# Rotary step of the query and key projections: normalize and rotate on VectorE from PSUM in per-head instructions, the closing add on GpSimd

## The chip, the cores and the metric

The kernel runs on one NeuronCore of a Trainium2 chip. Five engines work from queues of their own and meet at semaphores: TensorE (PE), VectorE (DVE), ScalarE (ACT), GpSimd (POOL) and SyncE (SP), which here issues most of the DMAs. SBUF and PSUM are the core's two on-chip memories; matmuls write PSUM, and GpSimd's work here reads and writes SBUF alone. The metric is the device time of one execution in microseconds (us), and the median of several runs is compared.

## What is computed

Four layers are chained on a batch of 32 sequences of 32 tokens with 512 features: a long convolution with a gated feed-forward network, attention over a paged cache with a mixture of experts, two low-rank layers, and a second gated network. The change lies in the attention's projections. Cut to them, the reference is:

```python
q = einsum('bsd,ed->bse', x, Wq).reshape(bsz, seqlen, HQ, D)     # HQ = 32 heads of D = 128
k = einsum('bsd,ed->bse', x, Wk).reshape(bsz, seqlen, HK, D)     # HK = 8
v = einsum('bsd,ed->bse', x, Wv).reshape(bsz, seqlen, HK, D)
def _rmsnorm(t, w):
    var = jnp.mean(t * t, axis=-1, keepdims=True)
    return t * jax.lax.rsqrt(var + EPS) * w
q, k = _rmsnorm(q, q_norm_w), _rmsnorm(k, k_norm_w)
def _rope(t, pos):
    cos, sin = jnp.cos(freqs)[:, :, None, :], jnp.sin(freqs)[:, :, None, :]
    t1, t2 = (t[..., :D // 2], t[..., D // 2:])
    return jnp.concatenate([t1 * cos - t2 * sin, t2 * cos + t1 * sin], axis=-1)
q, k = _rope(q, pos), _rope(k, pos)
```

So each head of 128 numbers is divided by its root mean square, weighted, and rotated: the result is the head times a cosine table plus the head with its halves exchanged times a signed sine table. The kernel folds the norm's weights into both tables ahead of this stage.

## The kernel before, in words

`project_phase` makes queries, keys and values. The 1024 tokens are 8 tiles (`TT`) of 128. The output columns are 12 groups of 512, four heads each (`REP` = 4): 8 groups of queries, 2 of keys, 2 of values. One step is one group's tile; 80 steps (`NQ`) are rotated, and the 16 of the values (`NV`) are only copied out. `rotary_steps` runs the same 80 steps on every engine, in a loop that is partly unrolled.

Each step has these parts; n is its number, and u = n mod 2 picks one of two buffers.

- PE, `project`: 12 matmuls (4 slices of the features, three passes of split float32: L114, L115, L116) of 128x512 into one of `ACC` = 4 accumulators `q_acc`. It waits for the weights at a group's first tile, and for VectorE to have read the accumulator of four steps ago (`normed`).
- ACT: squares `q_acc` into `q_sq` (L939), and later takes the root of the mean (L948, `q_rt`).
- DVE: sums the squares per head (L995, `q_ss`), inverts the root (L999, `q_rs`), multiplies the accumulator by it into `q_qn` (L1003), and makes `q_qs`, the exchanged halves times the sine table, in two instructions of 128x256 (L1010). A step later it adds `q_qc` and `q_qs` into `q_qr` (L988).
- POOL: `q_qc` = `q_qn` times the cosine table (L900).
- PE, `transpose`: four 128x128 transposes of `q_qr` into `q_tp` (L1040), two steps behind the projection, so between project(n) and project(n+1) stands transpose(n-2).
- ACT, `evacuate`: copies `q_tp` to `q_st` (L931), three steps behind. SP stores `q_st` to memory (L873).

Beside that, on tiles 1 to 4 of each group the next group's weights are split: ACT makes the high part of one slice (L924, `q_wh`), POOL the low part (L892, `q_wl`). SP loads the raw weights of a later group at tile 1. The order on each engine is the order of the code; nothing reorders it.

After the 80 steps PE goes on with the values' steps, with the last transposes between the first of them; ACT copies the values out (L961, `q_vs`). Then the attention phase begins.

Of the kernel before, what the change touches and what calls it, by code (L numbers as in the profile page):

```python
# [808 lines left out]
def project_phase(nc, d, g, cache):  # L809


    xh, xl = g["xh"], g["xl"]
    W = REP * D
# [3 lines left out]
    NV = V_GROUPS * TT  # L817
    ACC = 4
    with ExitStack() as ctx:
# [4 lines left out]
        sq = c.sb("q_sq", [P, REP, D])  # L824
        ss, rt, rs = ([c.sb(f"q_{x}{n}", [P, REP]) for n in range(2)] for x in ("ss", "rt", "rs"))
        qn, qc, qs, qr = ([c.sb(f"q_{x}{n}", [P, REP, D]) for n in range(2)] for x in ("qn", "qc", "qs", "qr"))
        st = [c.sb(f"q_st{n}", [P, BPT, REP, S]) for n in range(2)]
# [8 lines left out]
        w_hi, w_ready = c.sem("qkv_w_hi"), c.sem("qkv_w_ready")  # L836
        done, squared, summed, rooted, inverse, normed, cosed, sined, rotated, turned, staged, eps_set, v_staged = (
            c.sem(f"qkv_{n}") for n in ("done", "squared", "summed", "rooted", "inverse", "normed", "cosed", "sined",
                                        "rotated", "turned", "staged", "eps_set", "v_staged"))
        stored = [c.sem(f"qkv_stored{n}") for n in range(2)]  # L840
# [15 lines left out]
        with nc.Block() as block:  # L856
# [31 lines left out]
            @block.gpsimd  # L888
            def _(pool):
                def low_part(grp, slot, k):  # L890
                    pool.wait_ge(w_hi, grp * KT + k + 1)
                    nc.gpsimd.tensor_tensor(wl[slot][:, k], raw[slot][:, k], f32(wh[slot][:, k]), ALU.subtract).then_inc(w_ready, 1)  # L892

                def step(grp, slot, tile, n, table):
                    u = tile % 2
                    pool.wait_ge(normed, n + 1)
                    if not early(n, 2):
                        pool.wait_ge(rotated, n - 1)
                    tab = g["rope_c"][:, table, tile, :].rearrange("p (o n) -> p o n", o=1).to_broadcast([P, REP, D])
                    nc.gpsimd.tensor_tensor(qc[u][:], qn[u][:], tab, ALU.mult).then_inc(cosed, 1)  # L900
                    k = weight_piece(grp, tile)
                    if k is not None:
                        low_part(grp + 1, 1 - slot, k)

                for k in range(KT):
                    low_part(0, 0, k)
                cache.take_rows(pool, 0, 0)
                for j in range(VCH):
                    cache.load_values(0, j)
                rotary_steps(pool, step)  # L910
                for k in range(KT):
                    low_part(n_groups - 1, 1, k)

            @block.scalar
            def _(act):
# [18 lines left out]
                def step(grp, slot, tile, n, table):  # L934
                    u = tile % 2
                    act.wait_ge(done, n + 1)
                    if not early(n, 1):
                        act.wait_ge(summed, n)
                    nc.scalar.activation(sq[:], acc[tile % ACC][:], ACT.Square).then_inc(squared, 1)  # L939
                    if not early(n, 3):  # L940
                        evacuate(n - 3, 1 - u)
                    k = weight_piece(grp, tile)
                    if k is not None:
                        high_part(grp + 1, 1 - slot, k)
                    act.wait_ge(summed, n + 1)
                    if not early(n, 2):
                        act.wait_ge(inverse, n - 1)
                    nc.scalar.activation(rt[u][:], ss[u][:], ACT.Sqrt, bias=eps[:], scale=1.0 / D).then_inc(rooted, 1)  # L948

                for k in range(KT):  # L950
                    high_part(0, 0, k)
                rotary_steps(act, step)
                for n in range(NQ - 3, NQ):
                    evacuate(n, n % 2)
# [9 lines left out]
            def _(dve):  # L964
# [17 lines left out]

                def add(n, u):
                    dve.wait_ge(cosed, n + 1)
                    dve.wait_ge(sined, 2 * n + 2)
                    if not early(n, 2):
                        dve.wait_ge(turned, n - 1)
                    nc.vector.tensor_tensor(qr[u][:], qc[u][:], qs[u][:], ALU.add).then_inc(rotated, 1)  # L988

                def step(grp, slot, tile, n, table):  # L990
                    u = tile % 2
                    dve.wait_ge(squared, n + 1)
                    if not early(n, 2):
                        dve.wait_ge(rooted, n - 1)
                    nc.vector.reduce_sum(ss[u][:], sq[:], AX_X).then_inc(summed, 1)  # L995
                    if not early(n, 1):
                        add(n - 1, 1 - u)
                    dve.wait_ge(rooted, n + 1)
                    nc.vector.reciprocal(rs[u][:], rt[u][:]).then_inc(inverse, 1)  # L999
                    dve.wait_ge(inverse, n + 1)  # L1000
                    if not early(n, 2):
                        dve.wait_ge(cosed, n - 1)
                    nc.vector.tensor_tensor(qn[u][:], acc[tile % ACC][:], rs[u][:].rearrange("p (r o) -> p r o", o=1).to_broadcast([P, REP, D]),  # L1003
                                            ALU.mult).then_inc(normed, 1)
                    dve.wait_ge(normed, n + 1)
                    if not early(n, 2):
                        dve.wait_ge(rotated, n - 1)
                    for half in range(2):
                        tab = g["rope_s"][:, table, tile, half * hd:(half + 1) * hd].rearrange("p (o n) -> p o n", o=1).to_broadcast([P, REP, hd])
                        nc.vector.tensor_tensor(qs[u][:, :, half * hd:(half + 1) * hd], qn[u][:, :, (1 - half) * hd:(2 - half) * hd],  # L1010
                                                tab, ALU.mult).then_inc(sined, 1)

                rotary_steps(dve, step)
                add(NQ - 1, 1)

            @block.tensor
            def _(pe):
# [25 lines left out]
                def step(grp, slot, tile, n, table):  # L1043
                    project(grp, slot, tile, n)
                    if not early(n, 2):
                        transpose(n - 2, tile % 2)

                rotary_steps(pe, step)
                for n in range(NQ, NQ + NV):
                    project(n // TT, (n // TT) % 2, n % TT, n)  # L1050
                    if n < NQ + 2:
                        transpose(n - 2, n % 2)

# [1086 lines left out]
```

## Time and profile before

| what | value |
|---|---|
| median of 3 runs | 1972.92 us (1969.94 to 1973.67) |
| span of the profiled execution | 1968.5 us |
| projections, first to last matmul | 309.5 to 688.1 us of the span |
| DVE busy over the span | 66% |
| PE busy over the span | 87% |

The times file lists the runs' times and no separate time for the profiled execution, so its span is all that is known of it; it is 4.4 us under the median of the runs, and the working of the sum is done in span. The profile gives each engine's instructions with start and duration, what an engine's idle time ended with, and the clock that TensorE was granted (1.00 is full speed). A busy share over the whole span is a mean over stages with different limits, so one stage is read by itself.

### The profile page before, as it was taken

What the parts mean: (1) busy time and instruction counts of PE and PEld (TensorE: products, weight loads), DVE (VectorE), ACT (ScalarE), POOL (GpSimd) and SP (SyncE); (2) the same over time, 40 slices, a digit from 0 to 9 for tenths busy, and PEclk for the clock granted to TensorE, in tenths of its full rate; (3) what the DMA queues carried; (4) which work ended last, traced back from release to release, by engine and by line L of the source; (5) the groups of instructions that cost most, each with busy time, mean ns of one, the idle gap of its engine ahead of it and who ended that gap; (6) DMA issues with size and microseconds to landing.
All of it is one profiled execution on the core that took longest, in us unless ns stands there. A gap on an engine that the chain in (4) does not pass through costs nothing. (4 is left out here: it accounts for less than half of the span.)

```text
span 1968.5 us, 35047 instructions
## 1 busy us (share of the span) xinstructions
PE 1714.6 (87%) x9858; PEld 1426.3 (72%) x9858; DVE 1306.8 (66%) x3397; ACT 809.0 (41%) x1772; POOL 822.9 (42%) x936
## 2 busy tenths in 40 slices
PE   0699886888888979999999999999889994759988
PEld 0688774666666769899999999988768872547777
DVE  7244445999999168777887788778535542654573
ACT  1111113333333257777777777777501111532110
POOL 1012125555555146666666666666432213551000
PEclk9899998999999989999999999999989997879999
DMA  2511245232323267777778877787354426950112
GB/s 102 194 54 53 73 152 172 88 104 85 107 86 107 102 196 244 250 256 253 238 240 252 257 247 238 250 255 242 102 153 144 133 88 252 349 171 19 56 51 91
DMA packets 217598, 319.98 MB, mean 163 GB/s; under 512 B 20195, under 2 KB 160131, under 8 KB 215236
## 3 DMA queue, kind: packets, MB, share of 16 engines
q1 hardware_dynamic: 196628, 244.02, 37.9%
q0 software_dynamic: 20912, 75.25, 11.8%
q8 instruction: 29, 0.48, 0.1%
q14 instruction: 29, 0.24, 0.0%
HBM read 265.11 MB, written 54.08 MB: 162 GB/s over the span
## 5 line engine op out<-in xcount | busy, mean ns | idle before, releaser
L1201 POOL TENSOR_SCALAR a_pn<-a_pr,a_rc 128x544 f32<-128x544 f32 x256 | 183.8, 718 | 249.2 <-DVE a_rc L1324 249.1
L1376 PE MATMUL a_oo<-a_ptm,a_vb 128*128 128x128 f32 x2048 | 269.8, 275 | 0.9 <-ACT a_ob L1227 0.9
L1376 PEld LDWEIGHTS a_oo<-a_ptm,a_vb 128*128 128x128 f32 x2048 | 253.1, 191 | 1.3 <-issue 1.2
L1246 ACT ACTIVATE a_pr<-a_sm,a_mx 128x544 f32<-128x544 f32 x256 | 189.7, 741 | 11.4 <-DVE a_mx L1313 10.7
L1313 DVE CUSTOM_DVE_ANT_0 a_sm<-a_sc,a_mask 128x544 f32<-128x544 f32 x256 | 182.5, 713 | 14.5 <-issue 9.5
L900 POOL TENSOR_TENSOR q_qc<-q_qn,rope 128x512 f32<-128x512 f32 x80 | 121.9, 1524 | 153.0 <-DVE q_qn L1003 153.0
L114 PE MATMUL a_sc<-a_kh,a_qh 128*128 128x256 f32 (+1 forms) x512 | 170.5, 333 | 14.1 <-DVE a_kl L1283 13.0
L1283 DVE TENSOR_TENSOR a_kl<-a_kb,a_kh 128x384 fp32r<-128x384 f32 x256 | 172.6, 674 | 0.0
L1362 PE MATMUL a_tpm<-ident_sb,a_pn 128*128 128x128 f32 x1024 | 168.9, 288 | 2.8 <-POOL a_pn L1201 2.8
L114 PE MATMUL q_acc<-q_wh,xh 128*128 128x512 f32 x384 | 159.5, 415 | 9.3 <-POOL q_wl L892 9.3
L1236 ACT ACTIVATE a_kh<-a_kb 128x512 fp32r<-128x512 f32 x256 | 160.3, 626 | 2.6 <-PEq L856 2.6
L1089 POOL DMA_INDIRECT a_vb<-in_v_rows,a_vidx x128 | 147.9, 1156 | 24.8 <-issue 20.7
L116 PE MATMUL q_acc<-q_wh,xl 128*128 128x512 f32 x384 | 152.9, 398 | 0.0
L115 PE MATMUL q_acc<-q_wl,xh 128*128 128x512 f32 x384 | 152.7, 398 | 0.0
L1227 ACT ACTIVATE a_ob<-a_oo 128x128 f32<-128x128 f32 x256 | 70.9, 277 | 196.8 <-PE a_oo L1377 196.8
L1221 ACT ACTIVATE a_ptm<-a_tpm 128x512 f32<-128x512 f32 x256 | 150.1, 586 | 2.6 <-PE a_tpn L1363 2.6
L1010 DVE TENSOR_TENSOR q_qs<-q_qn,rope 128x256 f32<-128x256 f32 x160 | 148.5, 969 | 2.7
L115 PE MATMUL a_sc<-a_kl,a_qh 128*128 128x256 f32 (+1 forms) x512 | 148.3, 290 | 0.0
L116 PE MATMUL a_sc<-a_kh,a_ql 128*128 128x256 f32 (+1 forms) x512 | 148.0, 289 | 0.0
L1362 PEld LDWEIGHTS a_tpm<-ident_sb,a_pn 128*128 128x128 f32 x1024 | 108.2, 142 | 34.1 <-POOL a_pn L1201 3.5
L1185 POOL TENSOR_TENSOR a_kl<-a_kb,a_kh 128x128 fp32r<-128x128 f32 x256 | 115.4, 451 | 36.9 <-ACT a_kh L1236 36.8
L1324 DVE RECIPROCAL a_rc<-a_den 128x1 f32<-128x1 f32 x256 | 42.0, 164 | 131.5 <-ACT a_pr L1246 131.5
(295 smaller groups left out, 4091.1 us busy)
## 6 DMA issues: line engine op xcount, KB each, us to landing
a_kb<-in_kT_pages SPq DMA_DIRECT2D x512, 128.0 KB, 3.6
qk_scr<-q_st SPq DMA_DIRECT2D x80, 256.0 KB, 2.3
a_qk<-qk_scr SPq DMA_DIRECT2D x32, 640.0 KB, 6.5
gu_raw<-in_w_gu SPq DMA_DIRECT2D x33, 512.0 KB, 3.6
o_scr<-a_ob SPq DMA_DIRECT2D x32, 512.0 KB, 6.3
wo_o<-o_scr SPq DMA_DIRECT2D x8, 2048.0 KB, 8.5
e_raw<-in_w_e SPq DMA_DIRECT2D x30, 512.0 KB, 6.0
q_raw<-in_w_qkv SPq DMA_DIRECT2D x12, 1024.0 KB, 5.4
```

The costliest lines, as they stand in the source:

```text
L114: nc.tensor.matmul(out, w_hi, x_hi, start=start, stop=False)
L115: nc.tensor.matmul(out, w_hi, x_lo, start=False, stop=False)
L116: return nc.tensor.matmul(out, w_lo, x_hi, start=False, stop=stop)
L1010: nc.vector.tensor_tensor(qs[u][:, :, half * hd:(half + 1) * hd], qn[u][:, :, (1 - half) * hd:(2 - half) * hd], tab, ALU.mult).then_inc(si ...
L1201: nc.gpsimd.tensor_scalar(pn[v][:], pr[v][:], rc[:, v:v + 1], 1.0, ALU.mult, ALU.mult).then_inc(normed, 1)
L1221: nc.scalar.activation(ptm[q][:], tpm[q % 2][:], ACT.Copy).then_inc(moved_m, 1)
L1236: nc.scalar.activation(pages(kh[v], 0, NPP), kb[slot][:, :, h, :], ACT.Copy).then_inc(high, 1)
L1246: nc.scalar.activation(pr[v][:], sm[v][:], ACT.Exp, bias=mx[:, v:v + 1], scale=-1.0, accum_out=den[:, v:v + 1]).then_inc(exped, 1)
L1283: nc.vector.tensor_tensor(pages(kl[v], TOP, NPP), kb[slot][:, TOP:, h, :], f32(pages(kh[v], TOP, NPP)), ALU.subtract).then_inc(low, 1)
L1313: nc.vector.tensor_tensor_reduce(out=sm[v][:], in0=sc[v][:, SCORES], in1=mask[s][:], scale=-ATT_SCALE, scalar=3e38, op0=ALU.add, op1=ALU.m ...
L1362: nc.tensor.transpose(tpm[v][:, j, :], pn[v][:, j * P:(j + 1) * P], g["ident"][:])
L1376: nc.tensor.matmul(oo[:, v, :], vb[s][:, j, h * D:(h + 1) * D], ptm[u % 4][:, j, :], start=j == 0, stop=False)
```

## The change

VectorE no longer makes the normalized head `q_qn`. For each of the four heads one instruction multiplies the head in PSUM by its inverse root (one number per partition) and by the cosine table, into `q_qc`; another does the same with the halves exchanged by a reversed access pattern and with the sine table, into `q_qs`. That is eight SCALAR_TENSOR_TENSOR instructions of 128x128 in place of one of 128x512 and two of 128x256. They stand one step later than before: DVE's step n sums the squares of n, then inverts the root of n-1 and rotates n-1. The sum of `q_qc` and `q_qs` moves from DVE to POOL, which no longer multiplies. `q_sq` has two buffers. The transposes are three steps behind (`LAG`), the copies out four. On POOL a weight slice now stands ahead of the step's add; on ACT the copy out stands after the root. PE waits with its accumulators for `rotated` in place of `normed`, and with its transposes for POOL's `added`.

```diff
-                    pool.wait_ge(normed, n + 1)
-                    nc.gpsimd.tensor_tensor(qc[u][:], qn[u][:], tab, ALU.mult).then_inc(cosed, 1)
                     k = weight_piece(grp, tile)
                     if k is not None:
                         low_part(grp + 1, 1 - slot, k)
+                    pool.wait_ge(rotated, n + 1)
+                    if not early(n, 2):
+                        pool.wait_ge(turned, n - 1)
+                    nc.gpsimd.tensor_tensor(qr[u][:], qc[u][:], qs[u][:], ALU.add).then_inc(added, 1)
...
-                    nc.scalar.activation(sq[:], acc[tile % ACC][:], ACT.Square).then_inc(squared, 1)
-                    if not early(n, 3):
-                        evacuate(n - 3, 1 - u)
+                    nc.scalar.activation(sq[u][:], acc[tile % ACC][:], ACT.Square).then_inc(squared, 1)
...
                     nc.scalar.activation(rt[u][:], ss[u][:], ACT.Sqrt, bias=eps[:], scale=1.0 / D).then_inc(rooted, 1)
+                    if not early(n, LAG + 1):
+                        evacuate(n - (LAG + 1), u)
...
+                def exchanged(psum, r):
+
+                    whole = psum[:, r, :]
+                    return bass.AP(tensor=whole.tensor, offset=whole.offset + hd, ap=[whole.ap[0], [-hd, 2], [1, hd]])
+
+                def rotate(tile, n, table):
+                    u = tile % 2
+                    a = acc[tile % ACC]
+                    dve.wait_ge(rooted, n + 1)
+                    nc.vector.reciprocal(rs[u][:], rt[u][:]).then_inc(inverse, 1)
+                    dve.wait_ge(inverse, n + 1)
                     if not early(n, 2):
-                        dve.wait_ge(turned, n - 1)
-                    nc.vector.tensor_tensor(qr[u][:], qc[u][:], qs[u][:], ALU.add).then_inc(rotated, 1)
+                        dve.wait_ge(added, n - 1)
+                    for r in range(REP):
+                        nc.vector.scalar_tensor_tensor(qc[u][:, r, :], a[:, r, :], rs[u][:, r:r + 1], g["rope_c"][:, table, tile, :], ALU.mult, ALU.mult)
+                    for r in range(REP):
+                        last = nc.vector.scalar_tensor_tensor(qs[u][:, r, :].rearrange("p (t x) -> p t x", t=2), exchanged(a, r), rs[u][:, r:r + 1],
+                                                              g["rope_s"][:, table, tile, :].rearrange("p (t x) -> p t x", t=2), ALU.mult, ALU.mult)
+                    last.then_inc(rotated, 1)
...
-                            pe.wait_ge(normed, n - ACC + 1)
+                            pe.wait_ge(rotated, n - ACC + 1)
...
-                    pe.wait_ge(rotated, n + 1)
+                    pe.wait_ge(added, n + 1)
...
-                    if not early(n, 2):
-                        transpose(n - 2, tile % 2)
+                    if not early(n, LAG):
+                        transpose(n - LAG, (tile - LAG) % 2)
```

On VectorE one step in the unrolled part reads so before; the semaphores waited for stand in brackets:

```order
L995 TENSOR_REDUCE q_ss<-q_sq 128x4 [waits qkv_rooted,qkv_squared]
L988 TENSOR_TENSOR q_qr<-q_qc,q_qs 128x512 [waits qkv_turned,qkv_sined,qkv_cosed]
L999 RECIPROCAL q_rs<-q_rt 128x4 [waits qkv_rooted]
L1003 TENSOR_TENSOR q_qn<-q_acc,q_rs 128x512 [waits qkv_cosed,qkv_inverse]
L1010 TENSOR_TENSOR q_qs<-q_qn,rope 128x4x64 [waits qkv_rotated,qkv_normed]
L1010 TENSOR_TENSOR q_qs<-q_qn,rope 128x4x64
```

And so after, where L999 and L1001 are the cosine and the sine products of the step before:

```order
L1010 TENSOR_REDUCE q_ss<-q_sq 128x4 [waits qkv_rooted,qkv_squared]
L994 RECIPROCAL q_rs<-q_rt 128x4 [waits qkv_rooted]
L999 SCALAR_TENSOR_TENSOR q_qc<-q_acc,q_rs,rope 128x128 [waits qkv_added,qkv_inverse]
L999 SCALAR_TENSOR_TENSOR q_qc<-q_acc,q_rs,rope 128x128 x3
L1001 SCALAR_TENSOR_TENSOR q_qs<-q_acc,q_rs,rope 128x128 x4
```

Three instructions that read two SBUF tensors are gone from the step, seven of the eight new ones wait for nothing, and the closing add no longer stands between the sum and the reciprocal. On GpSimd, in the second half of a group's tiles and the slices before it, the queue before is:

```order
L892 TENSOR_TENSOR q_wl<-q_raw,q_wh 128x512 [waits qkv_w_hi]
L900 TENSOR_TENSOR q_qc<-q_qn,rope 128x512 [waits qkv_rotated,qkv_normed]
L892 TENSOR_TENSOR q_wl<-q_raw,q_wh 128x512 [waits qkv_w_hi]
L900 TENSOR_TENSOR q_qc<-q_qn,rope 128x512 [waits qkv_rotated,qkv_normed] x3
```

and after:

```order
L905 TENSOR_TENSOR q_qr<-q_qc,q_qs 128x512 [waits qkv_turned,qkv_rotated]
L895 TENSOR_TENSOR q_wl<-q_raw,q_wh 128x512 [waits qkv_w_hi]
L905 TENSOR_TENSOR q_qr<-q_qc,q_qs 128x512 [waits qkv_turned,qkv_rotated]
L895 TENSOR_TENSOR q_wl<-q_raw,q_wh 128x512 [waits qkv_w_hi]
L905 TENSOR_TENSOR q_qr<-q_qc,q_qs 128x512 [waits qkv_turned,qkv_rotated] x4
```

GpSimd keeps one 128x512 instruction for each step and one for each slice; what moved is that the step's own instruction comes behind the slice and waits for the eight products.

## Rows read from the trace of the kernel before

**Rows 1.** Busy time by stretch: projections, values, two of attention.

```profile
core 0: us, PE busy (x) PEld busy (x) DVE busy (x) ACT busy (x) POOL busy (x), PEclk, DMA share, GB/s
350.00:640.00 290.00, 241.37 (x1118) 179.50 (x1119) 285.24 (x420) 109.39 (x246) 158.11 (x106) 1.00 0.30 96
650.00:689.00 39.00, 38.49 (x165) 30.65 (x164) 0.00 (x0) 11.22 (x20) 5.06 (x4) 1.00 0.28 108
900.00:1100.00 200.00, 199.67 (x1516) 180.37 (x1515) 160.58 (x669) 145.39 (x362) 128.45 (x190) 1.00 0.78 248
```

**Rows 2.** Groups by line, projections (309.5 to 648): busy, mean ns | idle before.

```profile
L1010 DVE TENSOR_TENSOR q_qs<-q_qn,rope 128x256 f32<-128x256 f32 x160 | 148.5, 969 | 2.7
L1040 PE MATMUL q_tp<-ident_sb,q_qr 128*128 128x128 f32 x316 | 51.8, 287 | 54.9 <-DVE q_qr L988 54.9
```

**Rows 3.** Timeline of one step: start us, us, engine line.

```profile
400.53 0.17 DVE L999 RECIPROCAL q_rs<-q_rt 128x4 f32<-128x4 f32 x1
400.73 0.69 DVE L1003 TENSOR_TENSOR q_qn<-q_acc,q_rs 128x512 f32<-128x512 f32 x1
401.07 0.47 PE L114 MATMUL q_acc<-q_wh,xh 128*128 128x512 f32 x1
...
403.24 0.67 DVE L995 TENSOR_REDUCE q_ss<-q_sq 128x4 f32<-128x512 f32 x1
...
403.72 0.40 PE L116 MATMUL q_acc<-q_wh,xl 128*128 128x512 f32 x1
403.84 1.18 DVE L988 TENSOR_TENSOR q_qr<-q_qc,q_qs 128x512 f32<-128x512 f32 x1
...
405.07 0.66 PE L1040 MATMUL q_tp<-ident_sb,q_qr 128*128 128x128 f32 x4 [0.95 <-DVE q_qr L988]
```

**Rows 4.** Timeline, PE and ACT near the start and the end of the 80 steps.

```profile
314.67 0.40 PE L114 MATMUL q_acc<-q_wh,xh 128*128 128x512 f32 x1
...
321.57 0.48 PE L114 MATMUL q_acc<-q_wh,xh 128*128 128x512 f32 x1
...
645.56 0.48 PE L114 MATMUL q_acc<-q_wh,xh 128*128 128x512 f32 x1
...
648.64 0.66 PE L1040 MATMUL q_tp<-ident_sb,q_qr 128*128 128x128 f32 x4
649.05 0.48 PE L114 MATMUL q_acc<-q_wh,xh 128*128 128x512 f32 x1
649.33 0.60 ACT L931 ACTIVATE q_st<-q_tp 128x512 f32<-128x512 f32 x1 [2.35 <-PE q_tp L1040]
...
649.83 2.18 ACT L924 ACTIVATE q_wh<-q_raw 128x512 fp32r<-128x512 f32 x4
```

**Rows 5.** Each line's instructions: duration ns min/median/max, first and last start.

```profile
L988 DVE TENSOR_TENSOR q_qr<-q_qc,q_qs x80: 673/932/1177, 320.4 to 647.9; 128x512 f32<-128x512 f32 x80
L1010 DVE TENSOR_TENSOR q_qs<-q_qn,rope x160: 424/966/1524, 318.0 to 646.3; 128x256 f32<-128x256 f32 x160
L900 POOL TENSOR_TENSOR q_qc<-q_qn,rope x80: 1430/1527/1536, 318.1 to 646.0; 128x512 f32<-128x512 f32 x80
L892 POOL TENSOR_TENSOR q_wl<-q_raw,q_wh x48: 1265/1463/1477, 304.6 to 654.3; 128x512 fp32r<-128x512 f32 x48
```

**Rows 6.** Timeline of attention, DVE, two instructions in succession.

```profile
901.01 0.29 DVE L1300 TENSOR_TENSOR a_ql<-a_qk,a_qh 128x128 fp32r<-128x128 f32 x1
901.22 0.18 DVE L1301 TENSOR_TENSOR a_kl<-a_qk,a_kh 128x32 fp32r<-128x32 f32 x1
```

**Rows 7.** By line as in rows 5: instructions that read PSUM.

```profile
L1892 DVE SCALAR_TENSOR_TENSOR resid<-l_acc,vectors,resid x8: 739/742/745, 1780.1 to 1787.0; 128x512 f32<-128x512 f32 x8
L573 DVE SCALAR_TENSOR_TENSOR rope<-f_acc,vectors,rope x11: 1282/1284/1286, 113.6 to 222.4; 128x1024 f32<-128x1024 f32 x11
L1313 DVE CUSTOM_DVE_ANT_0 a_sm<-a_sc,a_mask x256: 701/712/726, 700.9 to 1410.6; 128x544 f32<-128x544 f32 x128
```

**Rows 8.** Timeline, gated network: one of L573's eleven, and GpSimd's work under it.

```profile
211.68 1.28 DVE L573 SCALAR_TENSOR_TENSOR rope<-f_acc,vectors,rope 128x1024 f32<-128x1024 f32 x1 [5.63 <-ACT rope L542]
...
212.13 3.00 POOL L472 TENSOR_TENSOR d_lo<-d_raw,d_hi 128x512 fp32r<-128x512 f32 x2 [7.98 <-ACT d_hi L468]
```

More of the change, by code:

```diff
@@ L818, in project_phase @@
     ACC = 4
+    LAG = 3
     with ExitStack() as ctx:
@@ L823, in project_phase @@
         wl = [c.sb(f"q_wl{n}", [P, KT, W], F32R) for n in range(2)]
-        sq = c.sb("q_sq", [P, REP, D])
+        sq = [c.sb(f"q_sq{n}", [P, REP, D]) for n in range(2)]
         ss, rt, rs = ([c.sb(f"q_{x}{n}", [P, REP]) for n in range(2)] for x in ("ss", "rt", "rs"))
-        qn, qc, qs, qr = ([c.sb(f"q_{x}{n}", [P, REP, D]) for n in range(2)] for x in ("qn", "qc", "qs", "qr"))
+        qc, qs, qr = ([c.sb(f"q_{x}{n}", [P, REP, D]) for n in range(2)] for x in ("qc", "qs", "qr"))
         st = [c.sb(f"q_st{n}", [P, BPT, REP, S]) for n in range(2)]
@@ L836, in project_phase @@
         w_hi, w_ready = c.sem("qkv_w_hi"), c.sem("qkv_w_ready")
-        done, squared, summed, rooted, inverse, normed, cosed, sined, rotated, turned, staged, eps_set, v_staged = (
-            c.sem(f"qkv_{n}") for n in ("done", "squared", "summed", "rooted", "inverse", "normed", "cosed", "sined",
-                                        "rotated", "turned", "staged", "eps_set", "v_staged"))
+        done, squared, summed, rooted, inverse, rotated, added, turned, staged, eps_set, v_staged = (
+            c.sem(f"qkv_{n}") for n in ("done", "squared", "summed", "rooted", "inverse",
+                                        "rotated", "added", "turned", "staged", "eps_set", "v_staged"))
         stored = [c.sem(f"qkv_stored{n}") for n in range(2)]
@@ L895, in step @@
                     u = tile % 2
-                    pool.wait_ge(normed, n + 1)
-                    if not early(n, 2):
-                        pool.wait_ge(rotated, n - 1)
-                    tab = g["rope_c"][:, table, tile, :].rearrange("p (o n) -> p o n", o=1).to_broadcast([P, REP, D])
-                    nc.gpsimd.tensor_tensor(qc[u][:], qn[u][:], tab, ALU.mult).then_inc(cosed, 1)
                     k = weight_piece(grp, tile)
@@ L936, in step @@
                     act.wait_ge(done, n + 1)
-                    if not early(n, 1):
-                        act.wait_ge(summed, n)
-                    nc.scalar.activation(sq[:], acc[tile % ACC][:], ACT.Square).then_inc(squared, 1)
-                    if not early(n, 3):
-                        evacuate(n - 3, 1 - u)
+                    if not early(n, 2):
+                        act.wait_ge(summed, n - 1)
+                    nc.scalar.activation(sq[u][:], acc[tile % ACC][:], ACT.Square).then_inc(squared, 1)
                     k = weight_piece(grp, tile)
@@ L952, in _ @@
                 rotary_steps(act, step)
-                for n in range(NQ - 3, NQ):
+                for n in range(NQ - (LAG + 1), NQ):
                     evacuate(n, n % 2)
@@ L994, in step @@
                         dve.wait_ge(rooted, n - 1)
-                    nc.vector.reduce_sum(ss[u][:], sq[:], AX_X).then_inc(summed, 1)
+                    nc.vector.reduce_sum(ss[u][:], sq[u][:], AX_X).then_inc(summed, 1)
                     if not early(n, 1):
[L997 to L1011, printed above, removed]
+                        before = table if tile else (1 if isinstance(grp, int) and grp > HK else 0)
+                        rotate((tile - 1) % TT, n - 1, before)
                 rotary_steps(dve, step)
-                add(NQ - 1, 1)
+                rotate(TT - 1, NQ - 1, 1)
             @block.tensor
@@ L1044, in step @@
                     project(grp, slot, tile, n)
-                    if not early(n, 2):
-                        transpose(n - 2, tile % 2)
+                    if not early(n, LAG):
+                        transpose(n - LAG, (tile - LAG) % 2)
                 rotary_steps(pe, step)
@@ L1050, in _ @@
                     project(n // TT, (n // TT) % 2, n % TT, n)
-                    if n < NQ + 2:
-                        transpose(n - 2, n % 2)
+                    if n < NQ + LAG:
+                        transpose(n - LAG, (n - LAG) % 2)
 class CacheLoads:
```

3 lines of the change are left out of this document (removed).

## The prediction

> **What bounds the kernel now.** I read the busy times by stretch first, since the 66% of VectorE over the whole span mixes stages. In the 290 us of the rotated steps VectorE is busy for 285.24 us, 98%, at a TensorE clock of 1.00; TensorE's 241.37 us leave gaps, ScalarE and GpSimd are at 38% and 55% [rows 1]. Then the groups by line: TensorE's idle time of 54.9 us in the stage ends with VectorE's add L988, ahead of the transposes [rows 2]. The timeline of one step shows why. VectorE has no gap in which it waits: sum at 403.24, add at 403.84, and so on, while TensorE ends its twelve matmuls and stands until 405.07 for the add [rows 3]. So this stage goes at VectorE's pace. From project(3) at 321.57 to project(81) at 645.56 are 78 steps: 4.154 us each [rows 4].
>
> Part of that pace is GpSimd's doing. L1010 takes 0.424 us at least and 0.966 in the median, L988 0.673 and 0.932 [rows 5]. Both read two SBUF tensors, and the longer ones lie beside a GpSimd instruction of about 1.5 us. After the rotated steps VectorE does nothing in this phase, and TensorE is busy for 38.49 of 39 us [rows 1], so what the 80 steps save is not taken back there.
>
> **VectorE after.** The step keeps the sum, which hands over after 0.60 us (403.24 to 403.84), and the reciprocal, after 0.20 us (400.53 to 400.73) [rows 3]. It loses L1003 (0.69 us) [rows 3], two L1010 (0.97 each on the mean) [rows 2] and L988 (0.93 in the median) [rows 5], and gains eight SCALAR_TENSOR_TENSOR of 128x128 with PSUM, a scalar per partition and a table in SBUF. That very form stands in the trace at 512 columns, 0.742 us, and at 1024, 1.284 us [rows 7]: 1.06 ns a column, so by estimate 0.742 - 384 x 0.00106 = 0.335 us at 128.
>
> A duration is not what an instruction costs its queue. L1300, 128x128 with two SBUF tensors, lasts 0.29 us, but the next starts 0.21 us after it [rows 6]; neither has to wait, and seven of the eight new ones don't either. The floor for one product is therefore 0.21 us. The new form lasts 0.045 us longer than L1300; if all of that holds up the queue, it is 0.26 us, which I take, because I can't tell from the rows which end of the instruction the scalar lengthens. The ceiling is 0.335 us, no overlap at all. The step comes to 0.60 + 0.20 + 8 x 0.26 = 2.88 us, between 2.48 and 3.48.
>
> Here a rule of the notes speaks against the change. The Trainium skill, "VectorE: DVE Perf Modes", section "The DRAIN you can't avoid", says that each VectorE instruction waits for the pipe to empty, whether semaphores stand between or not, and advises few instructions. Read as no overlap, it makes the step 3.48 us, a rival below; L1300's 0.21 us against 0.29 [rows 6] disagrees with that reading.
>
> The reversed halves cost nothing by my reading: L1010 runs over the same stretches of 64 numbers and its fastest is 0.424 us for 256 columns [rows 5], and 0.424 - 0.29 for the 128 further columns against L1300 is 1.05 ns each, the plain rate.
>
> **TensorE after.** It is then the slower one. In rows 3 its first matmul starts at 401.07 and the twelfth at 403.72, 2.65 us; one more start-to-start distance of 2.65/11 = 0.24 us and it could go on at 403.96. The four transposes take 0.41 us, from 648.64 to the next projection at 649.05 [rows 4]. So a step without waiting is 2.65 + 0.24 + 0.41 = 3.30 us; within its twelve the usual distance is nearer 0.233 (the first after a transpose is longer), so I take 3.29. A step without transposes is 12 x 0.233 = 2.80 us. The busy clock does not fall for it: where TensorE is busy for 199.67 of 200 us it is granted 1.00 as well [rows 1].
>
> **Who else could hold it.** GpSimd: the add is a 128x512 with two SBUF tensors like L900, 1.53 us, and a slice is 1.46 us [rows 5]. Both together are 2.99 us on four tiles of eight, under 3.29. The slice now stands ahead of the step's add, but it needs only ScalarE's high part, made right after the square, and the add waits for VectorE's products one step later, so the slice fills time in which GpSimd would wait. Products(n-3) end about 3.6 us after the end of project(n-2) (0.65 for the square, 2.88, a tail), the add at 5.1; TensorE wants it at the end of project(n), 6.6. The cover is 1.4 us; were it gone, TensorE would wait for the rest. VectorE's own new wait, for the add of two steps ago, has behind it all eight products: 4.1 us pass from the end of those products, and 2.99 at most are needed. The accumulator of n-4 is free 6.2 us before it is wanted. ScalarE does the same work in another order, 110 us in 290 [rows 1]. SP's store of the copied tile has two steps, 6.6 us, to land; it is behind the weights at most once in a group.
>
> **Where the ends come from.** The first projection, at the half clock, runs from 309.5 (the table of times before) to 314.67 [rows 4] and is not changed: 5.1 us. Two more without transposes: 5.6. Then project(3) to project(82) with one transpose step each: 80 x 3.29 = 263.2. Thirteen of the values' projections: 36.4. One wait is added: the last copy out is one projection later, and behind it on ScalarE stand the last four high parts (2.18 us) [rows 4] and the first copy of values. 0.60 + 2.18 + 0.60 + 0.15 for hand-overs is 3.5 us against one projection of 2.80 that may go ahead: 0.7 us of stall. The sum is 311.0 us. Before, it is 649.05 + 14 x 2.80 - 309.5 = 378.8 us [rows 4]. The difference is 67.8 us; the later stages move up unchanged. From the span: 1968.5 - 67.8 = 1900.7, and with the 4.4 us by which the median stands above that span, **1905 us**.
>
> **Rivals.**
> - VectorE stays the bound because the products don't overlap (the notes' rule above). For: no row shows this form twice in succession. Against: rows 6. With 0.335 us a product and 0.06 of hand-over the step is 3.54 us, so 80 x 0.25 = 20 us are lost: **1925 us**. It decides above (3.29 - 0.80)/8 = 0.31 us a product.
> - Slower than before: GpSimd shuts VectorE out of SBUF during its instructions, now with eight products a step in its way. For: L1010's 0.424 becomes up to 1.524, L988's 0.673 up to 1.177, beside GpSimd [rows 5]. Worked out as full exclusion of the products: 8 x 0.26 + 2.99 = 5.07 us on half of the tiles, 2.08 + 1.53 = 3.61 on the others, a mean of 4.34 against 4.154: 15 us slower, **1988 us**. It turns slower once more than 1.27 us of waiting (4.154 - 2.88) fall on a step. Against: L573 has the operands of the new form, spreads over 1282 to 1286 ns in eleven, and one of them lies under GpSimd's two instructions from 212.13 [rows 8]; L1313, PSUM and one SBUF tensor too, stays within 701 to 726 in 256 [rows 7].
> - The lags don't cover and TensorE waits for the add in the steps with weight slices, half a microsecond in 40 of them: 20 us, the same time as the first rival, but with TensorE's idle time ended by GpSimd.
> - The change does nothing, since something later absorbs it. In the rows nothing between the stages runs to a fixed time.
>
> **Chances.** The forecast 0.72, VectorE or the add still in the way by up to 20 us 0.20, part-exclusion that leaves 20 to 65 us of loss 0.03, full exclusion 0.04, no change 0.01. The range holds the first two: down to 1899, for a span with no stall and the fastest run; up to 1930. A difference of less than 0.2%, 4 us, is about what a measurement of this kernel can't tell from none: faster 0.95, same 0.01, slower 0.04.
>
> **What would show it.** In the profile after, the products' start-to-start distance should be 0.21 to 0.26 us, and their duration near 0.335 with little spread even beside GpSimd. VectorE's busy share of the stage should fall below 90%, with idle time ended by ScalarE's square, which TensorE paces; TensorE should start a projection each 3.29 us, with next to no idle time ahead of the transposes. The forecast is wrong if a product costs its queue over 0.31 us, if products spread to 1 us and more, or if TensorE's idle time ends with the add on GpSimd.

## The result and the profile after

| | before | after |
|---|---|---|
| median | 1971.43 us (1966.53 to 1973.67) | 1899.4 us (1895.9 to 1902.51) |
| ratio | | 0.9635, 95% interval 0.9616 to 0.9654 |
| span of the profiled execution | 1968.5 us | 1899.6 us |
| projections, start of the first and of the last matmul | 309.5 and 688.1 us | 311.9 and 618.2 us |
| length of that stretch | 378.6 us | 306.3 us |

The forecast was 1905 us, in a range from 1899 to 1930. The time fell by 72.0 us in the medians, and the projections became 72.3 us shorter, so the stage explains all of it. The two spans differ by only 68.9 us: in the profiled execution after, the first weights landed later, ScalarE's first high part started at 306.17 in place of 303.84 and the stage with it 2.3 us later, which nothing in the change touches, and what follows the stage took about 1 us more.

The busy times by stretch of the changed kernel, in the middle of the 80 rotated steps (to be read against rows 1; the columns are the same):

```profile
350.00:550.00 200.00, 200.00 (x992) 164.16 (x991) 181.40 (x620) 100.84 (x215) 119.72 (x94) 1.00 0.39 124
```

TensorE is busy for 200.00 of 200 us, at full clock; VectorE's share fell from 98% to 91%. The groups by line from 309.5 to 580 us, VectorE's four and TensorE's transposes (rows 2 has the transposes' 54.9 us of idle time before; now there is none):

```profile
L999 DVE SCALAR_TENSOR_TENSOR q_qc<-q_acc,q_rs,rope 128x128 f32<-128x128 f32 x320 | 90.1, 344 | 3.1
L1001 DVE SCALAR_TENSOR_TENSOR q_qs<-q_acc,q_rs,rope 128x128 f32<-128x128 f32 x320 | 89.4, 342 | 0.0
L1010 DVE TENSOR_REDUCE q_ss<-q_sq 128x4 f32<-128x512 f32 x80 | 54.8, 685 | 36.5 <-ACT q_sq L941 36.4
L994 DVE RECIPROCAL q_rs<-q_rt 128x4 f32<-128x4 f32 x80 | 13.4, 167 | 0.0
...
L1042 PE MATMUL q_tp<-ident_sb,q_qr 128*128 128x128 f32 x316 | 47.4, 273 | 0.0
```

VectorE now waits for ScalarE's square before its sum, 36.4 us in all. Of these 14.7 lie ahead of the very first sum, where the kernel before waits as long; behind it the wait is about 0.26 us in nearly every step. The square in turn waits for TensorE: the order of waiting is turned round. The timeline of one step, which answers to rows 3:

```profile
400.16 0.48 PE L114 MATMUL q_acc<-q_wh,xh 128*128 128x512 f32 x1
400.44 1.29 POOL L905 TENSOR_TENSOR q_qr<-q_qc,q_qs 128x512 f32<-128x512 f32 x1 [1.94 <-PE q_tp L1042]
...
400.63 0.69 DVE L1010 TENSOR_REDUCE q_ss<-q_sq 128x4 f32<-128x512 f32 x1 [0.27 <-ACT q_sq L941]
...
401.24 0.17 DVE L994 RECIPROCAL q_rs<-q_rt 128x4 f32<-128x4 f32 x1
...
401.44 1.13 DVE L999 SCALAR_TENSOR_TENSOR q_qc<-q_acc,q_rs,rope 128x128 f32<-128x128 f32 x4
...
401.69 1.29 POOL L895 TENSOR_TENSOR q_wl<-q_raw,q_wh 128x512 fp32r<-128x512 f32 x1
...
402.48 1.12 DVE L1001 SCALAR_TENSOR_TENSOR q_qs<-q_acc,q_rs,rope 128x128 f32<-128x128 f32 x4
...
403.03 0.60 PE L1042 MATMUL q_tp<-ident_sb,q_qr 128*128 128x128 f32 x4
...
403.39 0.48 PE L114 MATMUL q_acc<-q_wh,xh 128*128 128x512 f32 x1
```

The reader should take three numbers from it. Four cosine products start at 401.44 and the sine products at 402.48: 1.04 / 4 = 0.26 us a product. TensorE starts a projection at 400.16 and the next at 403.39: 3.23 us a step, 0.36 of it the transposes. GpSimd's slice at 401.69 runs right under the products, and they don't stretch. (The page puts GpSimd's wait at 400.44 down to the transposes. By the code the add at that place needs those of an earlier step, and VectorE's products end at 400.37; of several semaphores the profile names what ended last.)

The spread of each line's instructions, minimum, median and maximum, to be read against rows 5:

```profile
L999 DVE SCALAR_TENSOR_TENSOR q_qc<-q_acc,q_rs,rope x320: 340/344/352, 321.5 to 575.9; 128x128 f32<-128x128 f32 x160
L1001 DVE SCALAR_TENSOR_TENSOR q_qs<-q_acc,q_rs,rope x320: 339/343/344, 322.5 to 576.9; 128x128 f32<-128x128 f32 x160
L905 POOL TENSOR_TENSOR q_qr<-q_qc,q_qs x80: 1278/1292/1295, 323.7 to 577.3; 128x512 f32<-128x512 f32 x80
L895 POOL TENSOR_TENSOR q_wl<-q_raw,q_wh x48: 1262/1292/1312, 306.9 to 586.4; 128x512 fp32r<-128x512 f32 x48
```

640 products lie within 339 and 352 ns, where L1010 of the kernel before ran from 424 to 1524. GpSimd's instructions became shorter too, from 1.53 and 1.46 us to 1.29.

### The profile page after: what moved, and what is told of

Its sections match the earlier page's. It is cut to its first block and busy times, and to the rows that moved or that the text cites. A ratio compares the mean times of both kernels' runs of the same rounds, so it can differ in the third digit from the quotient of the medians.

```text
span 1899.6 us, 35160 instructions
## 1 busy us (share of the span) xinstructions
PE 1697.2 (89%) x9858; PEld 1433.4 (75%) x9858; DVE 1216.2 (64%) x3717; ACT 814.6 (43%) x1772; POOL 797.9 (42%) x936
## 5 line engine op out<-in xcount | busy, mean ns | idle before, releaser
L905 POOL TENSOR_TENSOR q_qr<-q_qc,q_qs 128x512 f32<-128x512 f32 x80 | 103.3, 1291 | 107.4 <-PE q_tp L1042 76.9
L1379 PE MATMUL a_oo<-a_ptn,a_vn 32*128 32x128 f32 x512 | 124.1, 322 | 0.0
```

## The experiments

My theory had four parts: VectorE's queue was the bound at 4.15 us a step; a product costs the queue 0.26 us, so that its step falls under TensorE's; the products don't collide with GpSimd because they read one tensor in PSUM; and the lags cover the longer chain. The rivals were that VectorE still sets the pace, that collisions decide, and that lags are either the whole gain or only a cushion. Each run below is compared with the kernel before on the same chip; "stretch" is from the start of the first projection matmul to the start of the last.

### Does a product cost the queue 0.26 us, and only without a wait?

Run serial_products:

```diff
+                        nc.vector.scalar_tensor_tensor(qc[u][:, r, :], a[:, r, :], rs[u][:, r:r + 1], ...).then_inc(product, 1)
+                        dve.wait_ge(product, n * 7 + (r + 1))
...
+                        if r < REP - 1:
+                            last.then_inc(product, 1)
+                            dve.wait_ge(product, n * 7 + (REP + r + 1))
```

> The changed kernel, but each of the eight products waits for the one ahead of it. My theory: a product costs VectorE's queue 0.26 us only because the next starts under its tail; with a wait it costs its 0.343 us and a hand-over of 0.03, so the step is 0.80 + 8 x 0.37 = 3.78 us, over TensorE's 3.24, VectorE is the bound again and the stage is 80 x 0.54 = 43 us longer: 1942 us. Rival (the products never overlapped, waits are free): no difference, 1899 us.

Measured: 1948.39 us, ratio 0.989 (0.987 to 0.991), 6 us more than expected; the stretch is 355.3 us, 49 more than in the changed kernel. Its timeline on VectorE:

```profile
401.82 0.68 DVE L1015 TENSOR_REDUCE q_ss<-q_sq 128x4 f32<-128x512 f32 x1
402.42 0.17 DVE L995 RECIPROCAL q_rs<-q_rt 128x4 f32<-128x4 f32 x1
402.62 1.51 DVE L1000 SCALAR_TENSOR_TENSOR q_qc<-q_acc,q_rs,rope 128x128 f32<-128x128 f32 x4
404.16 1.51 DVE L1003 SCALAR_TENSOR_TENSOR q_qs<-q_acc,q_rs,rope 128x128 f32<-128x128 f32 x4
405.59 0.68 DVE L1015 TENSOR_REDUCE q_ss<-q_sq 128x4 f32<-128x512 f32 x1
```

Four products take 1.54 us in place of 1.04, and the step is 3.77 us, as worked out (3.78). So the same arithmetic is worth 80 x (3.77 - 3.23) = 43 us more or less by the semaphores between independent instructions. The other 6 us of the 49 are not in that step. The profile has 5.8 us in which a sum of VectorE starts late with no releaser that it can name, more than half of it here:

```profile
438.85 0.69 DVE L1015 TENSOR_REDUCE q_ss<-q_sq 128x4 f32<-128x512 f32 x1 [3.04 <-issue]
```

What those stops are, and whether the added waits bring them about, stays open. The first rival of the prediction was possible in size and did not hold, since nothing waits between the products of the changed kernel. The Trainium skill, "VectorE: DVE Perf Modes", section "The DRAIN you can't avoid", says that leaving semaphores out of a chain does not skip the emptying of the pipe, so that a semaphore costs nothing extra. Here they cost 0.125 us each (1.54 - 1.04, over four), and the measurement decides. The section also says that a next instruction that is not "held" starts earlier; with this the trace agrees, as the products of the changed kernel last 0.344 us and start 0.26 apart. The prediction read the section without that sentence.

### Is TensorE the bound, and how much room has VectorE?

Run one_more_product and run three_more_products, with k = 1 and k = 3:

```diff
+                    for r in range(k):
+                        last = nc.vector.scalar_tensor_tensor(spare[:, r, :], a[:, r, :], rs[u][:, r:r + 1], g["rope_c"][:, table, tile, :], ALU.mult, ALU.mult)
                     last.then_inc(rotated, 1)
```

> The changed kernel with a ninth product in each step, written to a buffer that nobody reads. My theory: VectorE's step is 0.80 + 9 x 0.26 = 3.14 us, still under TensorE's 3.24: no difference, 1899 us, and VectorE's idle time shrinks by 0.26 us a step. Rival (VectorE still sets the pace): 80 x 0.26 = 21 us more, 1920 us.

> The changed kernel with three more products in each step, written to a buffer that nobody reads. My theory: VectorE's step is 0.80 + 11 x 0.26 = 3.66 us, over TensorE's 3.24, so 80 x 0.42 = 34 us more: 1933 us. Rival (VectorE sets the pace already): 80 x 0.78 = 62 us more, 1961 us. If a product cost its queue 0.34 us the step would be 4.5 us: 2000 us.

Measured: one more, 1899.62 us, ratio 0.9645 (0.9629 to 0.9661), a stretch of 306.1 us; three more, 1930.27 us, ratio 0.9798 (0.9776 to 0.982), 339.5 us. The busy times by stretch of both, one more first:

```profile
350.00:550.00 200.00, 200.00 (x991) 164.23 (x990) 196.69 (x682) 100.83 (x216) 118.72 (x93) 1.00 0.39 123
```

```profile
350.00:550.00 200.00, 187.99 (x878) 140.94 (x879) 197.83 (x713) 86.61 (x190) 105.05 (x83) 1.00 0.35 109
```

80 instructions more on VectorE cost nothing, since TensorE stays busy for 200 of 200 us; 240 more cost 33 us of the stretch, 31 in the medians, against 34 worked out from a step of 0.80 + 11 x 0.26 = 3.66 us. VectorE's room is therefore over 0.26 and under 0.78 us a step, which the sums put at 0.35.

### What are the lags worth?

Run lag_two:

```diff
-    LAG = 3
+    LAG = 2
...
-                        evacuate(n - (LAG + 1), u)
+                        evacuate(n - (LAG + 1), 1 - u)
```

> The changed kernel with the transposes two steps behind, as before the change, instead of three (copies out three behind). My theory: the add of n-2 ends about 4.95 us after the end of project(n-1), TensorE wants it after 3.2, so it waits in each step; two steps then take 4.98 + 0.36 + 3.04 = 8.4 us, 4.2 each: 1899 + 80 x 0.95 = 1975 us, the whole gain lost, with TensorE's idle time ended by the add on GpSimd. Rival (the lag is only a cushion): 1899 us.

Measured: 1977.67 us, ratio 1.0041 (1.0025 to 1.0057), a stretch of 388.6 us: slower than before the change. The timeline:

```profile
429.62 0.60 ACT L941 ACTIVATE q_sq<-q_acc 128x512 f32<-128x512 f32 x1 [2.71 <-PE q_acc L116]
...
433.30 1.27 POOL L905 TENSOR_TENSOR q_qr<-q_qc,q_qs 128x512 f32<-128x512 f32 x1 [2.32 <-DVE q_qs L1001]
...
434.62 0.65 PE L1042 MATMUL q_tp<-ident_sb,q_qr 128*128 128x128 f32 x4 [1.40 <-POOL q_qr L905]
...
438.12 0.60 ACT L941 ACTIVATE q_sq<-q_acc 128x512 f32<-128x512 f32 x1 [2.72 <-PE q_acc L116]
```

From the square at 429.62 to the add's end at 434.57 are 4.95 us, and TensorE starts its transposes at 434.62. Two steps take 438.12 - 429.62 = 8.50 us (8.4 worked out). Run before_lags_only does the other half alone: the lags of three and four steps and the second buffer of squares, in the kernel before.

```diff
+    LAG = 3
...
-                        evacuate(n - 3, 1 - u)
...
+                        evacuate(n - (LAG + 1), u)
...
-                        transpose(n - 2, tile % 2)
+                        transpose(n - LAG, (tile - LAG) % 2)
```

> The kernel before with the change's lags alone (two buffers of squares, transposes three and copies out four steps behind, copy out behind the root). My theory: VectorE's queue is the bound and is unchanged, no difference, 1971 us, with TensorE's idle time moved elsewhere. Rival (the lags bring the gain): towards 1900 us.

Measured: 1972.55 us, ratio 1.0003 (0.9993 to 1.0012). So the lag brings nothing by itself, and without it the rest brings nothing either.

### And the step by which VectorE rotates behind its sum?

Run same_step:

```diff
-                    if not early(n, 1):
-                        before = table if tile else (1 if isinstance(grp, int) and grp > HK else 0)
-                        rotate((tile - 1) % TT, n - 1, before)
+                    rotate(tile, n, table)
```

> The changed kernel, but VectorE rotates step n in step n itself, right behind its sum of squares, instead of n-1. My theory: VectorE then waits for ScalarE's root: from the sum's start 0.69 + 0.03 + 0.30 + 0.03 = 1.05 us pass to the reciprocal in place of 0.60, the step is 1.05 + 0.20 + 8 x 0.26 = 3.33 us, a little over TensorE's 3.24: 7 to 9 us more, about 1907 us, VectorE's idle time ended by the root. Rival (the step behind is only a cushion): 1899 us.

Measured: 1905.97 us, ratio 0.9672 (0.9656 to 0.9689), a stretch of 316.0 us, 9.7 more. The timeline on VectorE:

```profile
430.83 0.67 DVE L1010 TENSOR_REDUCE q_ss<-q_sq 128x4 f32<-128x512 f32 x1
431.87 0.18 DVE L994 RECIPROCAL q_rs<-q_rt 128x4 f32<-128x4 f32 x1 [0.36 <-ACT q_rt L948]
432.08 1.13 DVE L999 SCALAR_TENSOR_TENSOR q_qc<-q_acc,q_rs,rope 128x128 f32<-128x128 f32 x4
433.13 1.11 DVE L1001 SCALAR_TENSOR_TENSOR q_qs<-q_acc,q_rs,rope 128x128 f32<-128x128 f32 x4
```

The reciprocal comes 1.04 us behind the sum's start instead of 0.61, which puts VectorE's step at 3.33 us, just over TensorE's. The interval lies just above that of the changed kernel, and the trace has the wait.

### Where did the kernel before lose its time?

Run before_small_cosine leaves VectorE's instructions as they were:

```diff
-                    nc.gpsimd.tensor_tensor(qc[u][:], qn[u][:], tab, ALU.mult).then_inc(cosed, 1)
+                    nc.gpsimd.tensor_tensor(qc[u][:, 0, 0:4], qn[u][:, 0, 0:4], g["rope_c"][:, table, tile, 0:4], ALU.mult).then_inc(cosed, 1)
```

> The kernel before with GpSimd's cosine product cut from 128x512 to 128x4 elements (the rest of the cosine part is zero, so that part of the rotation is left out); VectorE's instructions are the same. My theory: part of VectorE's 4.15 us a step was waiting for SBUF while GpSimd ran; without it the step is 0.60 + 0.60 + 0.20 + 0.72 + 2 x 0.36 = 2.84 us, plus up to 0.5 where the weight slice collides, about TensorE's own pace: 1900 to 1908 us, without one instruction less on VectorE. Rival (VectorE's instructions are slow by themselves): 1971 us.

Measured: 1898.15 us, ratio 0.9625 (0.9606 to 0.9644), a stretch of 305.7 us. Its groups by line, 350 to 550 us:

```profile
L989 DVE TENSOR_TENSOR q_qr<-q_qc,q_qs 128x512 f32<-128x512 f32 x62 | 48.4, 781 | 0.0
L1011 DVE TENSOR_TENSOR q_qs<-q_qn,rope 128x256 f32<-128x256 f32 x124 | 47.2, 422 | 2.1
...
L996 DVE TENSOR_REDUCE q_ss<-q_sq 128x4 f32<-128x512 f32 x62 | 42.6, 687 | 14.7 <-ACT q_sq L940 13.7
```

This is the most instructive run. The sine products fell from 969 to 422 ns on the mean by nothing but the absence of GpSimd's cosine product, VectorE waits for the square, TensorE is the bound. The collisions with one GpSimd instruction were worth as much as the whole change. The first steps, in which VectorE is still behind and waits for nothing, show its own pace:

```profile
319.11 0.67 DVE L996 TENSOR_REDUCE q_ss<-q_sq 128x4 f32<-128x512 f32 x1
319.70 0.68 DVE L989 TENSOR_TENSOR q_qr<-q_qc,q_qs 128x512 f32<-128x512 f32 x1
...
321.91 0.68 DVE L996 TENSOR_REDUCE q_ss<-q_sq 128x4 f32<-128x512 f32 x1
322.50 1.19 DVE L989 TENSOR_TENSOR q_qr<-q_qc,q_qs 128x512 f32<-128x512 f32 x1
...
325.22 0.68 DVE L996 TENSOR_REDUCE q_ss<-q_sq 128x4 f32<-128x512 f32 x1
```

A step is 2.80 us, and 3.31 where the add meets a weight slice. The first steps of the changed kernel:

```profile
320.67 0.69 DVE L1010 TENSOR_REDUCE q_ss<-q_sq 128x4 f32<-128x512 f32 x1 [2.03 <-ACT q_sq L941]
...
323.55 0.67 DVE L1010 TENSOR_REDUCE q_ss<-q_sq 128x4 f32<-128x512 f32 x1
...
326.42 0.68 DVE L1010 TENSOR_REDUCE q_ss<-q_sq 128x4 f32<-128x512 f32 x1
```

Here a step is 2.88 us. So the old six instructions by themselves are no more work for VectorE than the new ten. Run before_idle_gpsimd cuts the weight slices too:

```diff
-                    nc.gpsimd.tensor_tensor(wl[slot][:, k], raw[slot][:, k], f32(wh[slot][:, k]), ALU.subtract).then_inc(w_ready, 1)
+                    nc.gpsimd.tensor_tensor(wl[slot][:, k, 0:4], raw[slot][:, k, 0:4], f32(wh[slot][:, k, 0:4]), ALU.subtract).then_inc(w_ready, 1)
```

> The kernel before with both of GpSimd's instructions of the stage cut to four columns (cosine product and the low part of the weights; that part of the product and the weights' low parts are left out). My theory: VectorE's step falls to 0.60 + 0.60 + 0.20 + 0.72 + 0.72 = 2.84 us, TensorE's 3.24 sets the pace: 1898 us, as with the small cosine product alone, but VectorE's add L988 at 0.68 us throughout. Rival (VectorE has more to it than the collisions): over 1898 us.

Measured: 1892.5 us, ratio 0.9598 (0.957 to 0.9626), 5.6 us under the run before, but with a stretch of 305.6 us, the same. The add has come down to 681 ns and VectorE's idle time is up; 3.2 of the 5.6 us lie at the stage's start, where TensorE waited 6.13 us for the first weights' low parts in place of 9.30; the rest is no more than single executions differ by.

### Does the operand's place in PSUM spare the products the collisions?

Run products_from_sbuf:

```diff
+                    nc.scalar.activation(xs[tile % 4][:], acc[tile % ACC][:], ACT.Copy).then_inc(copied, 1)
...
-                    a = acc[tile % ACC]
+                    a = xs[tile % 4]
+                    dve.wait_ge(copied, n + 1)
```

> The changed kernel, but ScalarE first copies each accumulator to SBUF (0.6 us a step, in its idle time) and the same eight products read that copy, so that they have two SBUF tensors and not one. My theory: what spared the products GpSimd's time is that their head lies in PSUM; from SBUF they and GpSimd's two instructions of 1.29 us exclude each other, 8 x 0.26 + 2.58 = 4.7 us in steps with a weight slice, and at least 8 x 0.26 + 1.29 = 3.4 in the others, about 4.0 on the mean: 1899 + 80 x 0.8 = 1963 us, products spread from 0.34 to 1.3 us and more. Rival (short instructions slip past GpSimd's whatever they read): 1899 us.

Measured: 1949.28 us, ratio 0.9886 (0.9854 to 0.9917), a stretch of 357.0 us. A step with a weight slice, VectorE and GpSimd:

```profile
401.03 0.67 DVE L1016 TENSOR_REDUCE q_ss<-q_sq 128x4 f32<-128x512 f32 x1
401.18 1.27 POOL L907 TENSOR_TENSOR q_qr<-q_qc,q_qs 128x512 f32<-128x512 f32 x1 [1.80 <-DVE q_qs L1007]
401.62 0.16 DVE L1000 RECIPROCAL q_rs<-q_rt 128x4 f32<-128x4 f32 x1
...
401.82 2.60 DVE L1005 SCALAR_TENSOR_TENSOR q_qc<-q_xs,q_rs,rope 128x128 f32<-128x128 f32 x4
402.41 1.33 POOL L897 TENSOR_TENSOR q_wl<-q_raw,q_wh 128x512 fp32r<-128x512 f32 x1
...
404.34 1.12 DVE L1007 SCALAR_TENSOR_TENSOR q_qs<-q_xs,q_rs,rope 128x128 f32<-128x128 f32 x4
405.39 0.67 DVE L1016 TENSOR_REDUCE q_ss<-q_sq 128x4 f32<-128x512 f32 x1
```

The same instructions, from SBUF, stand until GpSimd has done when they meet it: four cosine products need 2.60 us in place of 1.13, and the step is 4.36 us; without a slice it is 3.34. The Trainium skill, "SBUF — State Buffer", section "Who interferes with whom", has the rule: a VectorE instruction with two SBUF inputs contends with a GpSimd instruction that reads SBUF, and one with at most one SBUF input, outside the modes that use two ports, does not. The two runs, at most 352 ns from PSUM and up to 1397 ns from SBUF, agree. My sum gave 1963 us and was 14 too high, nearly all of it in the steps with a slice, 4.36 us in place of 4.7. It let GpSimd's time hide under the sum and the reciprocal alone, and 0.64 us of the add's 1.27 does lie there (401.18 to 401.82). But of the 1.92 us from there to the slice's end at 403.74 the cosine products lost only 1.48 (404.34 - 401.82, less 1.04), so 0.44 us more blocked nothing.

### Why on GpSimd, of all engines, the add?

Run add_on_vector puts it behind the products on VectorE:

```diff
+                    dve.wait_ge(rotated, n + 1)
+                    if not early(n, 2):
+                        dve.wait_ge(turned, n - 1)
+                    nc.vector.tensor_tensor(qr[u][:], qc[u][:], qs[u][:], ALU.add).then_inc(added, 1)
...
-                    nc.gpsimd.tensor_tensor(qr[u][:], qc[u][:], qs[u][:], ALU.add).then_inc(added, 1)
```

> The changed kernel with the closing add back on VectorE behind the products. My theory: VectorE's step is 2.88 + 0.11 for the wait on its own products + 0.60 = 3.6 us, over TensorE's 3.24, so 80 x 0.36 = 29 us more: 1928 us; GpSimd's slice lies under the products, not under the add, so that the add stays at 0.68 us. Rival (add and GpSimd's slice collide as in the kernel before): half of the steps 0.5 us longer still, 1948 us.

Measured: 1953.31 us, ratio 0.9905 (0.9885 to 0.9924). I missed by 25 us, and the rival that I had priced at 1948 held. The timeline where a slice runs:

```profile
414.60 1.29 POOL L895 TENSOR_TENSOR q_wl<-q_raw,q_wh 128x512 fp32r<-128x512 f32 x1 [3.04 <-ACT q_wh L922]
415.01 1.42 DVE L1003 TENSOR_TENSOR q_qr<-q_qc,q_qs 128x512 f32<-128x512 f32 x1
```

The add starts at 415.01 and ends at 416.43, 0.54 us behind the slice's end at 415.89. I had taken the slice to lie under the products; but ScalarE's queue waits for VectorE's sum in each step, so with VectorE slower the high part, for which the slice waits, comes late too. Run add_on_vector_small_slice takes that one cause away:

```diff
+                    nc.gpsimd.tensor_tensor(wl[slot][:, k, 0:4], raw[slot][:, k, 0:4], f32(wh[slot][:, k, 0:4]), ALU.subtract).then_inc(w_ready, 1)
```

> The changed kernel with the closing add on VectorE, as in an earlier run, and GpSimd's weight slices cut to four columns (the weights' low parts are left out). That run took 1953 us against 1928 expected; its trace has the add at 0.69 us where GpSimd is idle and at 1.42 beside a slice. My theory: without the slices each step is 3.60 us: 1928 us. Rival (something else cost the 25 us): 1950 us.

Measured: 1922.34 us, ratio 0.9749 (0.9721 to 0.9777); the add takes 692 ns on the mean, against 1077, and the stretch is 335.2 us, 28.9 more than in the changed kernel against 29 worked out. (The median is only 23 us above the changed kernel's. The first four slices are cut too, and TensorE waits 6.13 us for them in place of 9.24, which is 3 of the other 6.) So the add on GpSimd is worth 29 us by VectorE's time and as much again, 28 us (363.2 - 335.2), by the collision that it would bring back.

### A faster version

The stage's start is the last place with a wait that these runs pointed to: TensorE stands 9.2 us for the first weights, of which GpSimd's four low parts are 4.93. VectorE is idle there and GpSimd would be too, so nothing collides. Run first_low_on_vector:

```diff
-                for k in range(KT):
-                    low_part(0, 0, k)
...
+                for k in range(KT):
+                    dve.wait_ge(w_hi, k + 1)
+                    nc.vector.tensor_tensor(wl[0][:, k], raw[0][:, k], f32(wh[0][:, k]), ALU.subtract).then_inc(w_ready, 1)
```

> The changed kernel, with the low parts of the very first weights made by VectorE, which stands idle there, in place of GpSimd (four instructions of 128x512). An attempt at a faster version: GpSimd's four last 4.93 us and TensorE waits 9.2 us for them; VectorE's take 0.61 us each and follow ScalarE's high parts (2.19 us for four) by one, so TensorE starts about 4.93 - 2.3 = 2.5 us earlier: 1897 us, a ratio to the kernel before of 0.962 against 0.9635. The stage behind it is unchanged at 306 us. Rival (the start waits for the weights' load alone): 1899 us.

Measured: 1893.16 us, ratio 0.9605 (0.9592 to 0.9618). Its timeline at the start:

```profile
304.07 2.19 ACT L924 ACTIVATE q_wh<-q_raw 128x512 fp32r<-128x512 f32 x4 [7.58 <-DMA q_raw<-in_w_qkv]
...
304.81 2.50 DVE L985 TENSOR_TENSOR q_wl<-q_raw,q_wh 128x512 fp32r<-128x512 f32 x4 [3.75 <-ACT q_wh L924]
307.37 0.80 PE L114 MATMUL q_acc<-q_wh,xh 128*128 128x512 f32 x1 [6.91 <-DVE q_wl L985]
```

TensorE's wait is 6.91 us, 2.3 less, against 2.5 worked out. The median is 6 us under the changed kernel's, taken in another set of runs; the intervals of the two ratios just touch, and only 2.3 us of the difference is shown to come from the edit. Of the rest, 2.1 us in the profile is the weights' load, as ScalarE's first high part starts at 304.07 in place of 306.17. It is the fastest kernel of this study that leaves nothing out.

## Why the prediction was right, point by point

- **What bounds the stage: right.** VectorE before, TensorE after, shown by the idle time that changed sides and by one_more_product.
- **0.26 us a product: right.** It is 0.26; the duration, taken on the line through two rows of the same form, was 0.335 and is 0.343. VectorE's own step, 2.88 us in the sum, is 2.88 between the first steps' sums. The exchanged halves cost nothing, as it said: 342 ns against 344. The test that VectorE's busy share would fall below 90% missed by a little, since it is 91%: the busy time is 2.93 us a step (181.40 us in 62 steps of 3.23), because the last product, with nothing started under it, counts with its whole 0.34, and TensorE's step was shorter than I had it.
- **The step of TensorE: mis-sized by 0.06 us.** I had 3.29 and it is 3.23. The term is the four transposes. I took 0.41 us from a place where their weights had waited 0.47 us for VectorE's add; without a gap they cost 0.36. 80 x 0.05 is most of what the stage did better than the sum: 306.3 against 311.0 us, 4.7 us. The forecast of the whole missed by 5.6: the fall was 72.0 us and not 67.8, and the median before was 1971.43 in these runs and not the 1972.92 from which the 1905 was counted.
- **The stall at the end: right, and smaller.** 0.46 us of waiting for the first copy of values against 0.7 worked out.
- **GpSimd's terms: mis-sized on the safe side.** 1.53 and 1.46 us, taken from rows in which GpSimd itself had to wait for VectorE; they are 1.29 without collisions, 2.58 a step and not 2.99. The add ends 1.3 us before it is wanted (404.97 against 406.27), near the 1.4 of the prediction.
- **The accumulator's margin: wrong, without effect.** The prediction has it free 6.2 us before it is wanted. By its own terms the products that read it last end 3.6 us after the end of project(n-3), which is 0.3 after that of project(n-2), and project(n) starts 0.41 + 2.88 + 0.41 = 3.7 after that: 3.4 us of margin. In the trace it is 3.0 us, from the products' end at 400.37 to the projection at 403.39, and TensorE has not waited for it.
- **The lag: right.** A lag of three steps gives the chain two steps of TensorE, 6.6 us, and a lag of two gives it one, 3.3. The chain is 5.1 us by the sum, so two don't suffice and three do; lag_two and the changed kernel lie on its two sides.
- **The rivals.** No overlap (1925 us): such a state is possible, serial_products has 1948, but only with semaphores between. Exclusion by GpSimd (1988 us): the mechanism is real and products_from_sbuf shows it at 1949, but it does not reach instructions that read PSUM and one SBUF tensor, as rows 7 and 8 had it.
- **What the prediction did not see** is how much was due to the collisions. It said that a part of the pace was GpSimd's doing and then added up instructions; before_small_cosine shows that the collisions with the cosine product alone were the whole 72 us, for they pushed VectorE's step from under TensorE's (2.80 us, 3.31 with a slice) to 0.9 us over it on the mean (4.15).

## What to carry to other kernels

When an instruction with a fixed amount of work shows a median twice its minimum, look at what the other engine does beside it before counting instructions: here ten instructions a step, 2.88 us by themselves, beat six of 2.80, because the products read PSUM where the others read a second SBUF tensor beside GpSimd, and the add that needs two SBUF tensors left VectorE. Work that needs no result of its neighbour should stand without a semaphore, and independent small instructions cost their start-to-start distance, not their duration. When a stage is sped up, add up the new chain from the last producer to the engine that now is the bound, and give it as many steps of lag as that sum needs; here one too few gave all of it back.

## What the runs showed of the hardware that was not expected

- Both engines pay in a collision. GpSimd's 128x512 instruction took 1.46 to 1.53 us in the kernel before and 1.29 where VectorE reads from PSUM; in before_small_cosine a slice that starts at 401.90, while VectorE's sine products run to 402.22, lasts 1.48 us.
- A blocked instruction of VectorE waits for the end of GpSimd's and then still has most of its plain work to do: add_on_vector's add, 0.69 us where nothing collides, ends 0.54 us behind the slice.
- In products_from_sbuf only cosine products were stretched, up to 1397 ns, and none of 320 sine products over 345 ns; in the step shown GpSimd's two instructions are done before the sine products begin.
- Transposes that follow matmuls without a gap cost 0.36 us for four, against 0.41 where TensorE had waited for them, in the kernel before.
